# Grouped-query attention: queries kept in DRAM in the order of the tiles, with fewer DMAs

**Profiler page.** One profiled execution on the slowest core, in us unless ns is written; L12 is line 12 of the kernel. 1 busy time (PEld: TensorE's weight loads), 2 busy tenths in 40 slices (PEclk: granted clock), 3 DMA queues, 4 the chain that ended last, 5 costly groups with the idle time before them and its releaser, 6 DMA issues. The chain is left out here.

```text
span 3987.1 us, 66189 instructions
## 1 busy us (share of the span) xinstructions
PE 3517.8 (88%) x24420; PEld 2673.4 (67%) x24420; DVE 2631.2 (66%) x4953; ACT 2248.1 (56%) x4552; POOL 1184.8 (30%) x1598
## 2 busy tenths in 40 slices
PE   7999999996578988738888889969799999999979
PEld 6999999996457977512222222248789888888868
DVE  5666666666655665447778777624588788878843
ACT  5777777775433324215667666723467666667732
POOL 2323243331232443253333333030232332232210
PEclk9999999998789998857889888989999999999989
DMA  1000000000000000020000000020111010110010
GB/s 61 17 16 22 22 12 22 22 12 22 11 17 5 0 1 3 18 65 17 22 22 22 22 22 22 2 112 1 43 38 41 29 38 27 42 39 27 27 64 22
DMA packets 46547, 104.76 MB, mean 26 GB/s; under 512 B 28374, under 2 KB 29142, under 8 KB 39976
## 3 DMA queue, kind: packets, MB, share of 16 engines
q1 hardware_dynamic: 18408, 84.83, 6.1%
q0 software_dynamic: 27840, 15.91, 1.7%
HBM read 87.87 MB, written 12.32 MB: 25 GB/s over the span
## 5 line engine op out<-in xcount | busy, mean ns | idle before, releaser
L1538 DVE TENSOR_REDUCE ga5m_nm<-ga5m_M 128x1 f32<-128x1024 f32 x512 | 602.4, 1220 | 171.2 <-PE ga5m_M L1455 161.3
L1521 ACT ACTIVATE ga5m_pr<-ga5m_E 128x512 f32<-128x512 f32 (+1 forms) x683 | 535.0, 811 | 296.3 <-PE ga5m_E L1479 284.9
L352 POOL TENSOR_TENSOR all_X<-all_X,at_part 128x512 f32<-128x512 f32 x256 | 335.4, 1310 | 992.7 <-ACT at_part L532 992.6
L1479 PE MATMUL ga5m_E<-ga5m_Q,ga5m_K 51*128 51x512 bf16 x1024 | 295.4, 419 | 85.6 <-DMA ga5m_Q<-ga5m_mpart 69.7
L417 PE MATMUL at_A<-all_ident,at_prob 128*128 128x128 f32 x2304 | 340.1, 274 | 31.4 <-ACT at_prob L540 22.1
L1492 PE MATMUL ga5m_O<-ga5m_pr,ga_Vx 128*32 128x256 f32 x4096 | 353.2, 424 | 0.0
L1455 PE MATMUL ga5m_M<-ga5m_K,ga5m_Q 48*128 48x512 bf16 x1024 | 255.0, 430 | 61.1 <-DMA ga5m_Q<-ga_qs 43.9
L417 PEld LDWEIGHTS at_A<-all_ident,at_prob 128*128 128x128 f32 x2304 | 265.0, 140 | 60.3 <-DVE at_q1l L600 26.7
L616 DVE TENSOR_TENSOR at_pT1l<-at_A,at_pT1h 128x512 fp32r<-128x512 f32 (+1 forms) x384 | 235.8, 642 | 64.6 <-ACT at_pT1h L521 58.0
L1479 PEld LDWEIGHTS ga5m_E<-ga5m_Q,ga5m_K 51*128 51x128 bf16 x1024 | 68.4, 96 | 313.0 <-issue 164.8
L631 DVE CUSTOM_DVE_ANT_0 at_prob<-at_prob,at_slope 128x128 f32<-128x128 f32 (+7 forms) x256 | 231.5, 904 | 8.8
(11 more groups left out here) (384 smaller groups left out, 10702.1 us busy)
## 6 DMA issues: line engine op xcount, KB each, us to landing
at_raw<-in_pack SPq DMA_DIRECT2D x32, 1027.0 KB, 5.2
at_slope<-in_slopes SPq DMA_DIRECT2D x32, 512.0 KB, 4.2
ga5m_Q<-ga_qs POOLq DMA_DIRECT2D x128, 48.0 KB, 2.2
ga5m_Q<-ga5m_mpart SPq DMA_DIRECT2D x384, 1.0 KB
ga5m_Q<-ga_qs POOLq DMA_DIRECT2D x128, 32.0 KB, 2.2
ga_qs<-ga5s_part SPq DMA_DIRECT2D x6, 512.0 KB
all_X<-in_x SPq DMA_DIRECT2D x1, 2048.0 KB, 7.4
tq_raw<-in_gu SPq DMA_DIRECT2D x1, 2048.0 KB, 7.8
```

The source lines that it names most:

```text
L352: nc.gpsimd.tensor_tensor(X[:, t:t + 2, :], X[:, t:t + 2, :], part[(i - 1) % 2][:, :, :], ALU.add).then_inc(added, 1)
L1479: mm = nc.tensor.matmul(Eb[:, e % 3, :], K[n % SLOTS][rows, kt * P:(kt + 1) * P], Q[n % SLOTS][0][rows, j // 2, qh * 512:(qh + 1) * 512], ...
L1521: nc.scalar.activation(pr[:, a % NR:a % NR + b - a, :].rearrange("p a n -> p (a n)"), Eb[:, a % 3:a % 3 + b - a, :].rearrange("p a n -> p ...
L1538: nc.vector.tensor_reduce(nm[h % 2][:, r:r + 1], src[:, :], AX.X, ALU.max, negate=True).then_inc(m_read, 1)
```

**Timings so far.**

| what | value |
|---|---|
| median of 3 runs | 3988.59 us (3968.72 to 3989.05) |
| profiled execution | 3988.94 us, its span 3987.1 us |
| busy over the span | PE 88%, PEld 67%, DVE 66%, ACT 56%, POOL 30% |
| granted TensorE clock, mean | 0.932 |
| first block of scores (L1455) | 1771.3 us |
| products with keys (L1479) | 1811.0 to 2599.0 us |
| loads of Q (L1395) | 384 issues by GpSimd, median 594 ns |
| rows of maxima (L1435) | 384 issues by SyncE, median 573 ns |

**Reference program.**

```python
def _L1_attn_a_ref(x, Wq, Wk, Wv, Wo):
    D_MODEL, N_HEADS, N_KV = 256, 32, 8
    HEAD_DIM, N_GROUPS = 8, 4
    SCALE = HEAD_DIM ** (-0.5)
    b, s, _ = x.shape                          # 2, 1024
    q = einsum('bsd,ed->bse', x, Wq).reshape(b, s, 32, 8).transpose(0, 2, 1, 3)
    k = einsum('bsd,ed->bse', x, Wk).reshape(b, s, 8, 8).transpose(0, 2, 1, 3)
    v = einsum('bsd,ed->bse', x, Wv).reshape(b, s, 8, 8).transpose(0, 2, 1, 3)
    q, k = _apply_rope(q, k, s)                # features i and i + 4 of a head rotate together
    qg = q.reshape(b, N_KV, N_GROUPS, s, HEAD_DIM)
    scores = einsum('bkgqd,bkld->bkgql', qg, k) * SCALE
    attn = softmax(scores, axis=-1)
    out = einsum('bkgql,bkld->bkgqd', attn, v)
    out = out.reshape(b, 32, s, 8).transpose(0, 2, 1, 3).reshape(b, s, 256)
    return einsum('bsd,ed->bse', out, Wo)
...
x = x + _L1_attn_a_ref(_layernorm(x, axis=-1), ...)
```

**Modification.** In DRAM the queries are laid out as part, key head, feature, stretch of 512 tokens, query head, token, so that all that one feature of a unit needs stands in one piece of 8 KB. The columns of the query and key weights, and the rotary table, are permuted so that the features come out of the projection in the order in which they are stored. The two half tiles of Q become one tile with all four heads in every row; a unit is loaded by 12 DMAs (6 for K, 6 for Q) where there were 30, and the maxima of a half unit are written by 6 DMAs where there were 12. The queries are stored by 24 DMAs of 128 KB in pieces of 1 KB where there were 6 of 512 KB in pieces of 4 KB.

```diff
--- before.py
+++ after.py
@@ -1266,8 +1266,8 @@
     NKV, NQ, HD = 8, 4, 8
     NUNIT = BATCH * NKV
     scale = HD ** -0.5
-    qs = nc.dram_tensor(f"{name}_qs", (NKV * NQ, 3, HD, TOK), BF16, kind="Internal").ap()
-    ks = nc.dram_tensor(f"{name}_ks", (NKV, 3, HD, TOK), BF16, kind="Internal").ap()
+    qs = nc.dram_tensor(f"{name}_qs", (3, NKV, HD, TOK // 512, NQ, 512), BF16, kind="Internal").ap()
+    ks = nc.dram_tensor(f"{name}_ks", (3, NKV // 4, HD, 4, TOK), BF16, kind="Internal").ap()
     with Scope(nc, name) as o:
         AO = o.sb("AO", [P, NT, D])
         Vx = o.sb("Vx", [P, NT, NKV, 32])
@@ -1319,9 +1319,13 @@
                     for k in range(3):
                         for i, (src, m, M) in enumerate(work):
                             sp.wait_ge(cast_done, 3 * k + i + 1)
-                            dst = qs[m * 16:(m + 1) * 16, k] if i < 2 else ks[:, k]
-                            sp.dma_start(dst, part[i][0:M, k, :]).then_inc(stored, 16)
-                    sp.wait_ge(stored, 16 * 9)
+                            if i == 2:
+                                sp.dma_start(ks[k], part[i][0:M, k, :]).then_inc(stored, 16)
+                                continue
+                            for t in range(TOK // 512):
+                                sp.dma_start(qs[k, 4 * m:4 * m + 4, :, t], part[i][:, k, t * 512:(t + 1) * 512]
+                                             ).then_inc(stored, 16)
+                    sp.wait_ge(stored, 16 * (3 + 3 * 2 * (TOK // 512)))
 
         with Scope(nc, name + "m") as s:
             NH = 2 * NUNIT
@@ -1329,8 +1333,8 @@
             NE = NH * PER
             LEAD = 22
             NR = 18
-            HPG, ROWS, SLOTS = 2, 64, 3
-            Q = [[s.sb(f"Q{i}{x}", [P, HPG, SEQ], BF16) for x in range(2)] for i in range(SLOTS)]
+            ROWS, SLOTS = 64, 3
+            Q = [s.sb(f"Q{i}", [P, 2, NQ, 512], BF16) for i in range(SLOTS)]
             K = [s.sb(f"K{i}", [P, SEQ], BF16) for i in range(SLOTS)]
             pr = s.sb("pr", [P, NR, 512])
             nm = [s.sb(f"nm{i}", [P, 4 * NQ]) for i in range(2)]
@@ -1387,20 +1391,17 @@
                         at = g * ROWS
                         for q, w in TERMS:
                             rows = slice(at, at + w * HD)
-                            pool.dma_start(K[n % SLOTS][rows, :], ks[kv, 0:w, :, cols].rearrange("j d n -> (j d) n")
+                            pool.dma_start(K[n % SLOTS][rows, :], ks[0:w, kv // 4, :, kv % 4, cols]
                                            ).then_inc(q_in[n % SLOTS], 16)
-                            for x in range(2):
-                                for a in range(HPG):
-                                    head = kv * NQ + 2 * a + (g + x) % 2
-                                    pool.dma_start(Q[n % SLOTS][x][rows, a, :],
-                                                   qs[head:head + 1, q, :, cols].broadcast_to([w, HD, SEQ])
-                                                   ).then_inc(q_in[n % SLOTS], 16)
+                            pool.dma_start(Q[n % SLOTS][rows, :, :, :],
+                                           qs[q:q + 1, kv, :, 2 * b:2 * b + 2].rearrange("o d t s n -> o d (t s n)")
+                                           .broadcast_to([w, HD, 2 * NQ * 512])).then_inc(q_in[n % SLOTS], 16)
                             at += w * HD
 
                 def split(h):
                     pool.wait_ge(turned_out, h + 1)
                     if h >= 1:
-                        pool.wait_ge(max_in, 16 * 12 * h)
+                        pool.wait_ge(max_in, 16 * 6 * h)
                     nc.gpsimd.tensor_copy(mpart[:, 0, :], mT[:, :]).then_inc(split_done, 1)
                     pool.wait_ge(split_done, 5 * h + 1)
                     nc.gpsimd.tensor_tensor(mrem[:, 0, :], mT[:, :], mpart[:, 0, :],
@@ -1430,11 +1431,9 @@
                         sp.wait_ge(split_done, 5 * h + 2 * x + 1)
                         for g in range(2):
                             row = g * ROWS + NROW + x
-                            for a in range(HPG):
-                                at = 8 * g + 4 * a
-                                sp.dma_start(Q[n % SLOTS][0][row:row + 1, a, qh * 512:(qh + 1) * 512]
-                                             .rearrange("o (t n) -> o t n", n=P),
-                                             mpart[at:at + 4, x, :]).then_inc(max_in, 16)
+                            sp.dma_start(Q[n % SLOTS][row:row + 1, qh, 2 * g:2 * g + 2, :]
+                                         .rearrange("o s (t n) -> o (s t) n", n=P),
+                                         mpart[8 * g:8 * g + 8, x, :]).then_inc(max_in, 16)
 
             @block.tensor
             def _(pe):
@@ -1446,14 +1445,13 @@
                     if i >= 2:
                         pe.wait_ge(m_read, i - 1)
                     if kind == "row":
-                        g, a, qt = r // 8, r // 4 % 2, r % 4
-                        q0 = qh * 512 + qt * P
+                        slot, q0 = r // 4, r % 4 * P
                         if qh == 0 and r == 0:
-                            pe.wait_ge(q_in[n % SLOTS], 16 * (3 * 2 + 3 * 8) * (n // SLOTS + 1))
+                            pe.wait_ge(q_in[n % SLOTS], 16 * 12 * (n // SLOTS + 1))
                         for x in range(2):
-                            at = (g + x) % 2 * ROWS
+                            at = x * ROWS
                             mm = nc.tensor.matmul(out[:, x * 512:(x + 1) * 512],
-                                                  Q[n % SLOTS][x][at:at + NROW, a, q0:q0 + P],
+                                                  Q[n % SLOTS][at:at + NROW, qh, slot, q0:q0 + P],
                                                   K[n % SLOTS][at:at + NROW, x * 512:(x + 1) * 512],
                                                   start=True, stop=True)
                     elif kind == "max":
@@ -1474,10 +1472,10 @@
                         kt, j = divmod(k, NQ)
                         n, b, kv, qh = place(h)
                         if k == 0:
-                            pe.wait_ge(max_in, 16 * 12 * (h + 1))
+                            pe.wait_ge(max_in, 16 * 6 * (h + 1))
                         rows = slice(j % 2 * ROWS, j % 2 * ROWS + NROW + 3)
                         mm = nc.tensor.matmul(Eb[:, e % 3, :], K[n % SLOTS][rows, kt * P:(kt + 1) * P],
-                                              Q[n % SLOTS][0][rows, j // 2, qh * 512:(qh + 1) * 512], start=True, stop=True)
+                                              Q[n % SLOTS][rows, qh, j % 2 * 2 + j // 2, :], start=True, stop=True)
                     mm.then_inc(s_done, 1)
 
                 def values(h, kt, half):
@@ -1915,10 +1913,15 @@
         sign = np.where(np.arange(P) % width < width // 2, -1.0, 1.0).astype(f32)[:, None]
         return np.ascontiguousarray(np.stack([np.cos(ang), np.sin(ang) * sign], axis=1).astype(f32))
 
-    def rotary(w, width):
+    spread = np.arange(P) // 4 % 8
+    q_order = np.arange(256).reshape(8, 2, 2, 8).transpose(0, 3, 2, 1).ravel()
+    k_order = np.arange(64).reshape(2, 4, 8).transpose(0, 2, 1).ravel()
+
+    def rotary(w, width, order=slice(None)):
 
         wt = w.T
-        swapped = wt.reshape(D, -1, 2, width // 2)[:, :, ::-1, :].reshape(D, -1)
+        swapped = wt.reshape(D, -1, 2, width // 2)[:, :, ::-1, :].reshape(D, -1)[:, order]
+        wt = wt[:, order]
         return np.ascontiguousarray(np.stack([chunks(wt), chunks(swapped)], axis=1))
 
     h = np.array([[1]], f32)
@@ -1933,7 +1936,8 @@
         "wo0": np.ascontiguousarray(chunks(a["L0_attn_b_Wo"].T)),
         "chunk": (np.arange(P)[:, None] // 16 == np.arange(8)[None, :]).astype(f32),
         "hm": np.ascontiguousarray(np.stack([same * f32(-2.0 / 256), same * f32(2.0 / 256)], axis=1).astype(f32)),
-        "rope1": rope(8), "wq1": rotary(a["L1_attn_a_Wq"], 8), "wk1": rotary(a["L1_attn_a_Wk"], 8),
+        "rope1": rope(8)[spread], "wq1": rotary(a["L1_attn_a_Wq"], 8, q_order),
+        "wk1": rotary(a["L1_attn_a_Wk"], 8, k_order),
         "wv1": np.ascontiguousarray(chunks(a["L1_attn_a_Wv"].T)),
         "wo1": np.ascontiguousarray(chunks(a["L1_attn_a_Wo"].T)),
         "krows": np.ones((3, SEQ), bf16),
```

**Effect.** The kernel now needs 3.2% less time.

The changed kernel takes 3855.5 us (median of four runs, 3854.5 to 3858.5) against 3988.6 us (median of three runs); the ratio is 0.968, 95% interval 0.965 to 0.971. A fourth run of the kernel before took 5820.8 us; it has no trace and is left out of these numbers.

A forecast was written before the change was run, and what follows sets the result against it. The loop was taken as bound by its own chain of engines, TensorE and VectorE above all, and once a unit by a DMA. 80 + 19 - 2 = 97 us off 3988.6 gave 3891 us, range 3865 to 3925.

The forecast's parts named there:

- What held the loop: In the loop, GpSimd's 30 load issues make the split of the maxima 6.8 us late; all 13 TensorE stalls go.
- How long the twelve issues take: GpSimd's load issues for a unit: twelve take 6.5 us, at 0.54 us each, ending before the maxima are ready.
- The way to a slower kernel: GpSimd's issue time follows bytes: a unit's load 24 us for 16, about 4050 us; chance of slower 0.03.
- What one stall costs: Half unit with a stall 27.5 us, without 21.3: 6.2 us for each of 13, clock included, 80 us.
- The start: First unit's loads: 18 issues fewer, 10 us off the 43.9 us wait; the 9.2 us wait goes too: 19 us.
- 24 stores for 6: Storing the queries in 1 KB pieces, ahead of the loads: costs 2 us, as an estimate.
- The six DMAs of maxima for twelve: Path of the maxima in each half unit: shortened again, but only slack once the loads are fewer.

**Why the prediction had the mechanism right and the gain too small.**

The forecast was 3891 us, 97 us less, with a range from 3865; the kernel took 3855.5 us, 133 less.

**What held the loop.** The forecast said that GpSimd issues 30 loads ahead of the split of the maxima, so that the split is 6.8 us late and TensorE waits for the rows of maxima once in each of 13 units. This is the main cause, and it is shown. With the loads only moved behind the other half's split, and the old layout, 30 loads and 12 DMAs of maxima kept, the kernel took 3873.2 us beside 3992.3, and the 13 waits, 60.5 us before, were gone; the loop, from the first product with keys to the first turn of the output, took 671.9 us, against 792.6 before and 672.5 in the changed kernel. With 30 loads a unit put back into the changed kernel it took 3913.0 us and the 13 waits were back, shorter, 19.8 us in all. With the new layout in DRAM but 30 loads and 12 DMAs of maxima it took 4000.0 us: the order of the data is what allows fewer loads, and brings nothing by itself.

**How long the twelve issues take.** Forecast 6.5 us, ending before the maxima are ready; measured 6.8 us, with GpSimd then idle for 2.3 us. An issue's time did not follow its bytes: the median of all loads of Q is 584 ns for 64 to 192 KB, and was 594 ns for 16 to 48 KB. The Trainium skill says of descriptor generation, in "DMA: Bandwidth & Descriptors", section "Anatomy of one DMA — SWDGE (gpsimd) path", that one "can emit a lot of descriptors before the incremental cost shows up"; the trace agrees as far as it goes: a unit's loads were moved in 1024 packets by 12 issues and before in 1728 by 30, so 85 packets an issue for 58, and an issue took no longer. The way to a slower kernel, issues that grow with their bytes, thus did not come about.

**What one stall costs, the step that failed.** The forecast took 27.5 - 21.3 = 6.2 us from the two halves of one unit and multiplied by 13, which gave 80 us. Over the whole loop the 13 halves with a stall take 27.2 to 32.7 us, 29.8 in the mean, and those of the changed kernel, all without a stall, 20.9: 13 x 8.9 = 116 us, and the other halves gave the few us more that make 120.1. So one stall cost 8.9 us and not 6.2. The unit that was read had one of the shorter waits (3.99 us, where the mean was 4.7) and also one of the shortest spells of low clock behind it, 7 us; behind another wait of 4.0 us the clock stayed at 1.2 GHz for 16 us, and that half took 30.3 us. The stalled halves repeat in threes, about 30.3, 32.3 and 27.4 us, and the unit that was read is one of the cheap third ones. The 60.5 us of waiting cost 120 us, and more than half of that is time in which TensorE did the same products more slowly: it was busy for 710.5 us of the loop before and for 643.6 after, 66.9 us less, at a mean granted clock of 0.88 and 0.99, while its time without work fell by 53.2 us. With the loads only moved, busy time and clock were the same as in the changed kernel, 643.2 us and 0.99. That the clock and not the wait alone does it is seen too where 30 loads and only 6 DMAs of maxima left short waits: in the traced execution nine of 0.8 to 1.3 us kept 2.4 GHz and cost about their own length, four of 2.9 to 3.1 us brought 1.2 GHz and cost 25.8 us for 11.7 us. The Trainium skill describes this in "TensorE: Matmul & The Clock Gate", section "HAM oscillation — how this bites in real kernels": a wait for data in each pass of a loop lowers the clock, so that the next pass starts cold each time. The trace agrees: the granted clock was 0.50 behind the stalls, in one case for 16 us.

**The start.** Forecast 19 us, measured 13.7. The 9.2 us wait for the first maxima went, as forecast. But the first wait, for the first unit's queries, fell by 3.8 us and not by 10. The issues did end 9 us sooner; then the transfer was what was waited for. Before, the first scores began 1.6 us behind the unit's last issue, and now 6.4 us (1767.1 - 1760.7). The loads in the stretch at the start, KB and median us from issue to landing, before:

```profile
ga5m_Q<-ga_qs POOLq DMA_DIRECT2D x24, 48.0 KB, 2.2
...
ga5m_Q<-ga_qs POOLq DMA_DIRECT2D x24, 16.0 KB, 1.9
```

and after:

```profile
ga5m_Q<-ga_qs POOLq DMA_DIRECT2D x6, 192.0 KB, 3.5
...
ga5m_Q<-ga_qs POOLq DMA_DIRECT2D x6, 64.0 KB, 4.8
```

The same bytes are issued in 6.7 us for 16.3, and each load lands later; half of what the issues gave is given back. The forecast had put this later landing at nothing.

**The other terms.** 24 stores for 6 let the loads begin at 1750.6 for 1750.1, with all ahead of them 0.6 us earlier: 1.1 us, where the forecast had an estimate of 2 us with no measurement behind it. The six DMAs of maxima for twelve were forecast to be mere slack behind fewer loads, and are: with twelve of them put back the loop took 673.6 us for 672.5. Without fewer loads they would not have been, since with 30 loads a unit six of them instead of twelve take the kernel from 4000.0 to 3913.0 us, as the rows of maxima then come sooner behind the late split. The terms as measured: 120.1 + 13.7 and 0.6 behind the loop are 134.4 us of span, 3987.1 - 3852.7.

**What to carry to other kernels.**

Look for short work that others wait for standing behind a long run of DMA issues on the same engine; moving the issues behind it, here a change of two lines, gave 119 us of 3992, where the whole change gave 133 of 3989. When a wait repeats, read all of its instances before multiplying: what one costs is measured by the length of the whole pass with and without it, over many passes, since TensorE's clock behind a wait can cost as much as the wait, as it did here. The one that was read and the two behind it would have been enough: their stalled halves average 30.0 us, where the first takes 27.5. Two changes that shorten the same wait do not add up; price the second one in a kernel that has the first.

**What was not expected of the hardware.**

Equal waits of TensorE cost unequal spells at 1.2 GHz: 7 us behind one of 3.99 us and 16 us behind one of 4.03 us, in the same loop. In the one traced execution that has shorter waits, those of 0.8 to 1.3 us brought none and those of 2.9 to 3.1 us each did.

The first unit's loads, 960 KB in 12 DMAs issued back to back and with the next unit's right behind them, were landed only 6.4 us behind their last issue, where 30 smaller ones with the same bytes were landed 1.6 us behind it. The Trainium skill has a fit for one DMA issued by GpSimd, in "DMA: Bandwidth & Descriptors", section "Anatomy of one DMA — SWDGE (gpsimd) path": 2.0 us and the bytes at 436 GB/s. By it an estimate for one load of 192 KB is 2.5 us, and for one of 48 KB 2.1 us. The traces have 3.5 and 2.2 us in the median at the start, so the large loads are above the fit and the small ones near it. That several large ones were under way at once may be why; no run here has one alone.
